# Loading the second head group in the first stage, pacing the scatters by the exponentials, and issuing the rows of the maxima from ScalarE

### Which function is being tuned?

```python
mod = silu(c) @ wmod                       # sa, ca, ga, sb, cb, gb per batch
h = layernorm(x) * (1 + ca) + sa
q, k, v = rotary(h @ qkv_w + qkv_b)        # 16 heads of 16; v is not rotated
attn = softmax(where(causal, q @ k.T / 4, -inf))
x = x + ga * ((attn @ v) @ out_w + out_b)
h = layernorm(x) * (1 + cb) + sb
tidx, w = route(h)                         # sigmoid scores + bias, 2 of 4 groups, top 4 of 16
y = sum_e combine[:, e] * (silu(h @ w1[e].T) * (h @ w3[e].T)) @ w2[e].T
y = y + (silu(h @ ws1.T) * (h @ ws3.T)) @ ws2.T
x = x + gb * y
```

### Which lines change?

Four things change. The 20 loads of group 1 are issued in chunks 8 to 13 of the first stage instead of at the start of attention; to free their place in QO and KO, `r` has one buffer instead of two and other tiles of the first stage move. The maxima keep a lead of 160 plus 4 per step from step 0 on, where they had none up to step 10 and then caught up by step 36. Each scatter waits on GpSimd for the exponential that stands before it in the order, and the pump of the first half's routing and scatters runs at 0.9 items a step from group 12 on, where it ran at 0.7 in group 12 and 1.7 after. The four DMAs that carry the rows of the maxima are issued from ScalarE's queue, up to two steps after the transpose, instead of from GpSimd's.

```diff
--- before.py
+++ after.py
@@ -125,7 +125,11 @@
     u(("bank1",))
     u(("bank7",))
 
+    rows, attending = [], False
+
     def unit(name, *at):
+        if name == "nturn":
+            rows.append([1 if attending else 0, ("nrows", *at)])
         if name in ("max", "nturn", "o_proj", "o_turn", "o_logits", "cnt"):
             u(name, *at)
         o(name, *at)
@@ -157,6 +161,13 @@
                     unit(*x[1])
 
     turns = []
+
+    def send_rows():
+        for x in list(rows):
+            x[0] -= 1
+            if x[0] < 0:
+                rows.remove(x)
+                o(*x[1])
 
     def between(c, k):
         if c + 1 < 16:
@@ -189,6 +200,7 @@
                     o("qk", c, m, f)
                     fill(c)
                 between(c, 4 * z + m % 2)
+                send_rows()
             for half in (0, 1):
                 o("rot", c, z, half)
                 if half == 0:
@@ -205,6 +217,9 @@
             o("loadv", 0)
             early.extend(max_items(0))
             total = len(early)
+        if 8 <= c < 14:
+            for part in range((c - 8) * NL // 6, (c - 7) * NL // 6):
+                o("loadg", 1, part)
     o("hi", 15)
     o("lo", 14)
     o("lo", 15)
@@ -212,6 +227,8 @@
         maximum(early.pop(0))
     while turns:
         unit(*turns.pop(0)[1])
+    send_rows()
+    attending = True
 
     o("attend")
     u.banks = [4, 5, 6]
@@ -290,8 +307,6 @@
 
     part0 = chain(route(0), scatter(0))
     proj = [project(b) for b in range(4)]
-    for part in range(NL):
-        o("loadg", 1, part)
     mu = [item for g in range(1, 16) for item in max_items(g)]
     done = 0
 
@@ -320,8 +335,8 @@
             if g % 4 == 3:
                 pumps.append([proj[g // 4], -8.0, 2])
             if g >= 8:
-                pumps.append([part0, 0.0, 0.7 if g == 12 else 1.7 if g > 12 else 1.4])
-        want = min(len(mu), max(160 * max(0, n - 10) // 26, 0) if n < 37 else 160 + 4 * (n - 36))
+                pumps.append([part0, 0.0, 0.9 if g >= 12 else 1.4])
+        want = min(len(mu), 160 + 4 * (n - 36))
         quota = (want - done) // 2 * 2
         at = done
         ahead = order[n + 1] if n + 1 < len(order) else None
@@ -515,39 +533,42 @@
 
         set2 = 2 * 4 * T * 2
         pools = [Arena(nc, nh_end, qo_at), Arena(nc, v_at + 16 * 68 * 4, int(nc.sbuf_usable_end))]
-        late_pools = [Arena(nc, qo_at, qo_at + set2), Arena(nc, ko_at, ko_at + set2)]
+        one = 4 * T * 2
+        late_pools = [Arena(nc, qo_at + one, qo_at + set2), Arena(nc, ko_at + one, ko_at + set2)]
 
         def A_(name, shape, dt, pools=pools):
             size = (int(np.prod(shape[1:])) * (2 if dt == BF16 else 4) + 31) // 32 * 32
             pool = next(p for p in [*pools, *late_pools] if p.at + size <= p.end)
             return pool(name, shape, dt)
 
-        pt = [A_(f"pt{w}", [128, 3, 4, 512], BF16, late_pools) for w in range(PT_)]
-        vst = A_("vst", [128, 2, 4, 4, 68], F32, late_pools)
-        wm_s = A_("wm_s", [128, 2, 1536], F32)
+        pt = [A_(f"pt{w}", [128, 3, 4, 512], BF16, late_pools if w < 2 else pools) for w in range(PT_)]
+        ta = A_("ta", [128, 2, 512], F32, late_pools)
+        tb = A_("tb", [128, 2, 512], F32, late_pools)
+        r_at = next(p.at for p in pools if p.at + 8192 <= p.end)
+        r = A_("r", [128, 4, 512], F32)
+        pe_at = next(p.at for p in pools if p.at + 16384 <= p.end)
+        pe_ = A_("pe_", [128, 2, 4, 512], F32)
+        wm_s = nc.alloc_sbuf_tensor_at("wm_s", [128, 2, 1536], F32, offset=pe_at)
+        graw = nc.alloc_sbuf_tensor_at("graw", [4, 4, 256], F32, offset=pe_at + 12288)
+        gneg = nc.alloc_sbuf_tensor_at("gneg", [4, 2, 256], F32, offset=r_at)
+        gsg = nc.alloc_sbuf_tensor_at("gsg", [4, 2, 256], F32, offset=r_at + 2048)
+        vst = A_("vst", [128, 2, 4, 4, 68], F32)
+        xt = A_("xt", [128, XT, 4, 256], F32)
+        xn = A_("xn", [128, 2, 4, 256], F32)
+        hT = A_("hT", [128, 2, 2, 512], F32)
+        rC = A_("rC", [128, T], F32)
+        rS = A_("rS", [128, T], F32)
         cT_s = A_("cT_s", [128, 2, 4], F32)
         ce = A_("ce", [128, 2, 4], F32)
         cd = A_("cd", [128, 2, 4], F32)
         cr = A_("cr", [128, 2, 4], F32)
         sc = A_("sc", [128, 2, 4], F32)
         cons = A_("cons", [128, 2, 128], F32)
-        graw = A_("graw", [4, 4, 256], F32)
-        gneg = A_("gneg", [4, 2, 256], F32)
-        gsg = A_("gsg", [4, 2, 256], F32)
         wqk_s = A_("wqk_s", [128, 2, 512], F32)
         wv_s = A_("wv_s", [128, 2, 256], F32)
         bqk_s = A_("bqk_s", [128, 4], F32)
         bv_s = A_("bv_s", [128, 2], F32)
         bvB = A_("bvB", [128, 2, 128], F32)
-        r = A_("r", [128, 2, 4, 512], F32)
-        pe_ = A_("pe_", [128, 2, 4, 512], F32)
-        rC = A_("rC", [128, T], F32)
-        rS = A_("rS", [128, T], F32)
-        xt = A_("xt", [128, XT, 4, 256], F32)
-        xn = A_("xn", [128, 2, 4, 256], F32)
-        hT = A_("hT", [128, 2, 2, 512], F32)
-        ta = A_("ta", [128, 2, 512], F32)
-        tb = A_("tb", [128, 2, 512], F32)
         st6 = A_("st6", [128, 2, 4, 6], F32)
         mv = A_("mv", [128, 2, 4, 2], F32)
         ve = A_("ve", [128, 2, 4], F32)
@@ -628,7 +649,11 @@
         yg_n = 0
         yg_slot, yg_done = {}, {}
         n_yg = [0] * YG
+        n_exp, scat_exp = 0, {}
         for name, *at in o.items:
+            n_exp += name == "exp"
+            if name == "scat":
+                scat_exp[tuple(at)] = n_exp - 1
             if name == "exp" and diag(at[1]):
                 n_cut += 1
                 o.nth["cut"][tuple(at)] = n_cut
@@ -1593,12 +1618,14 @@
                     q.wait_ge(s["rsum"], 4 * c + 4)
                     if c >= PT_:
                         q.wait_ge(s[f"w_p{w}"], w_done[c - PT_])
-                    act.activation(pt[w][:, 0], r[:, c % 2], ACT.Copy).then_inc(s["p_hi"], 1)
+                    act.activation(pt[w][:, 0], r[:, :, :], ACT.Copy).then_inc(s["p_hi"], 1)
                 elif name == "lo":
                     (c,) = at
                     q.wait_ge(s["p_rest"], c + 1)
                     act.activation(pt[c % PT_][:, 1], pe_[:, c % 2], ACT.Copy).then_inc(s["p_mid"], 1)
                 elif name == "attend":
+                    for k in (0, 1):
+                        q.wait_ge(s[f"w_v{k}"], 8 * 16)
                     q.wait_ge(s["rsum"], 64)
                     q.wait_ge(s["rot"], 64)
                     q.wait_ge(s["xn"], 16)
@@ -1614,12 +1641,25 @@
                     if before is not None:
                         q.wait_ge(s["pv"], o.n("pv", *before))
                     act.activation(P[:, pbuf(g, i, p), :, 0:n], PB[:, 2 * p:2 * p + 2, 0:n], ACT.Exp, scale=0.25).then_inc(s["exp"], 1)
+                elif name == "nrows":
+                    g, p = at
+                    k3 = (g + 2) % 3
+                    q.wait_ge(s["nl"], o.n("nturn", g, p))
+                    q.wait_ge(s[f"l_g{k3}"], 16 * NL * (g // 3 + 1))
+                    for j in (0, 1):
+                        for k in (0, 1):
+                            row = (96, 32)[j] + k
+                            act.dma_start(QO[row:row + 1, k3, 2 * p + j, :].rearrange("o (t q) -> o t q", q=128),
+                                          nh[16 * j:16 * j + 16, p, k, :]).then_inc(s[f"w_nm{p}"], 16)
                 elif name == "oc":
                     b, gi, c = at
                     n = 4 * (4 * b + gi) + c
                     q.wait_ge(s["pv"], o.n("pv", 4 * b + gi, STEPS.index((c, 4 * c + 3))))
                     if n >= OS:
                         q.wait_ge(*packed[n - OS])
+                    else:
+                        for w in range(PT_):
+                            q.wait_ge(s[f"w_p{w}"], n_w[w])
                     act.activation(osb[:, n % OS], PB[:, 7, :], ACT.Copy).then_inc(s["oc"], 1)
                 elif name == "o_turn":
                     b, t = at
@@ -1716,32 +1756,26 @@
                 elif name == "rot":
                     c, z, half = at
                     q.wait_ge(s["rot"], 4 * c + 2 * z + half + 1)
-                    if c >= 2:
-                        q.wait_ge(s["p_rest"], c - 1)
-                    pool.tensor_tensor(r[:, c % 2, 2 * z + half, :], ta[:, half], tb[:, half],
+                    if c:
+                        q.wait_ge(s["p_rest"], c)
+                    else:
+                        q.wait_ge(s["gate"], 8)
+                    pool.tensor_tensor(r[:, 2 * z + half, :], ta[:, half], tb[:, half],
                                        (ALU.subtract, ALU.add)[half]).then_inc(s["rsum"], 1)
                 elif name == "hi":
                     (c,) = at
                     q.wait_ge(s["p_hi"], c + 1)
                     q.wait_ge(s["rsum"], 4 * c + 4)
+                    q.wait_ge(s["m_gate"], 1)
+                    q.wait_ge(s["w_mod"], 16)
                     if c >= 2:
                         q.wait_ge(*lo_done[c - 2])
```

(13 more changed lines are left out.)

### What did one profiled run look like?

The page is one execution under the profiler, slowest core; times in us unless marked ns, Lnnn a source line. Parts: engine busy times, 40 slices in busy tenths (PEclk is TensorE's granted clock), DMA queues, the critical chain, the costliest instruction groups (busy, mean ns, idle before and its releaser), DMA issues.

```text
span 3323.3 us, 61013 instructions
## 1 busy us (share of the span) xinstructions
PE 2940.9 (88%) x22500; PEld 1617.6 (49%) x22500; DVE 2242.5 (67%) x5047; ACT 1782.1 (54%) x2736; POOL 1316.6 (40%) x1685
## 2 busy tenths in 40 slices
PE   7888699999999999899989878788877899999886
PEld 4433133334333334333333222227867788999775
DVE  7787398888888888999978656313921125555455
ACT  3322457666566665566555445565644555666222
POOL 6855111224422245221357556343045523441355
PEclk9989799999999999999989888899988999999898
DMA  4833513222322223212324433144355545664455
GB/s 163 207 108 94 113 40 63 61 66 67 86 62 54 54 69 102 49 31 60 76 92 125 108 88 95 54 135 140 93 166 164 169 136 163 178 183 139 143 175 152
DMA packets 290690, 359.05 MB, mean 108 GB/s; under 512 B 65404, under 2 KB 243212, under 8 KB 290140
## 3 DMA queue, kind: packets, MB, share of 16 engines
q1 hardware_dynamic: 259516, 279.94, 31.1%
q0 software_dynamic: 30208, 71.87, 7.2%
q10 hardware_dynamic: 672, 3.34, 0.4%
HBM read 206.25 MB, written 139.21 MB: 104 GB/s over the span
## 4 chain that ended last, share of the span: by engine, by line
PE 54%; DVE 11%; ACT 10%; issue 7%; another core or an unknown queue 3%; POOL 2%; DMA 1%; SPq 1%; DVEq 0%; ACTq 0%; POOLq 0%
PE PB L1140 13%; ACT P L1616 9%; PE PB L1067 9%; PE PB L1156 9%; DVE mx L1435 7%; PE PB L1014 6%; PE PB L1037 6%; PE PB L1050 5%; PE PB L1125 2%; PE PB L1081 2%; PE PB L1104 1%; POOL x_slots L1811 1%; PE PB L1017 0%; POOL P L1763 0%
## 5 line engine op out<-in xcount | busy, mean ns | idle before, releaser
L1435 DVE TENSOR_REDUCE mx<-PB 128x1 f32<-128x512 f32 (+3 forms) x2560 | 1405.7, 603 | 289.8 <-PE PB L1014 145.3
L1616 ACT ACTIVATE P<-PB 128x1024 f32<-128x1024 f32 (+3 forms) x1280 | 1100.0, 894 | 747.9 <-PE PB L1050 705.3
L1014 PE MATMUL PB<-KO,QO 64*128 64x512 bf16 (+3 forms) x2560 | 775.1, 358 | 80.9 <-DVE mx L1435 54.5
L1067 PE MATMUL PB<-P,V 128*17 128x512 f32 (+3 forms) x5120 | 610.5, 549 | 15.8 <-POOL P L1763 15.8
L1037 PE MATMUL PB<-QO,KO 64*128 64x512 bf16 (+3 forms) x2560 | 547.9, 358 | 56.4 <-ACT P L1616 30.6
L1050 PE MATMUL PB<-QO,KO 34*128 34x512 bf16 (+3 forms) x2560 | 539.0, 356 | 47.7 <-remote 38.3
L1014 PEld LDWEIGHTS PB<-KO,QO 64*128 64x128 bf16 x2560 | 203.8, 94 | 761.6 <-DVE mx L1435 542.7
L1546 DVE TENSOR_TENSOR haT<-sl,PB 64x128 f32<-64x128 f32 x350 | 101.5, 290 | 559.6 <-ACT sl L1695 383.2
L1140 PE MATMUL PB<-xT,ws 128*128 128x128 f32 x3432 | 446.6, 281 | 16.3 <-issue 9.6
L1763 POOL TENSOR_SCALAR_AFFINE_SELECT P<-P 128x256 f32<-128x256 f32 x512 | 207.5, 415 | 601.6 <-ACT P L1616 597.4
L1140 PEld LDWEIGHTS PB<-xT,ws 128*128 128x128 f32 x3432 | 420.3, 198 | 20.5 <-issue 11.7
(11 more groups left out here) (179 smaller groups left out, 3317.0 us busy)
## 6 DMA issues: line engine op xcount, KB each, us to landing
xq<-x_slots SPq DMA_DIRECT2D x286, 128.0 KB
qk_parts<-pt SPq DMA_DIRECT2D x192, 128.0 KB, 2.4
KO<-qk_parts SPq DMA_DIRECT2D x192, 128.0 KB, 3.9
y_slots<-yo SPq DMA_DIRECT2D x191, 128.0 KB
QO<-qk_parts SPq DMA_DIRECT2D x64, 256.0 KB, 3.6
rden<-rden_rows SPq DMA_DIRECT2D x256, 64.0 KB
y_slots<-mx SPq DMA_DIRECT2D x95, 128.0 KB
v_rows<-vst SPq DMA_DIRECT2D x16, 544.0 KB, 3.4
```

What stands on the lines that cost most here:

```text
L1014: mm = pe.matmul(PB[:, bank, 0:n], QO[half, k3, j, 128 * t:128 * t + 128], KO[half, k3, j, 512 * kc:512 * kc + n], start=True, stop=True)
L1067: mm = pe.matmul(PB[32 * j:32 * j + 17, 7, c0:512], V[:, g % 2, kt, 17 * j:17 * j + 17], P[:, pbuf(g, i, j // 2), j % 2, 0:n], start=kt == ...
L1435: dve.tensor_reduce(mx[:, j, t, kc:kc + 1], PB[:, u.bank[item], 0:n], AX.X, ALU.max).then_inc(s["mx"], 1)
L1616: act.activation(P[:, pbuf(g, i, p), :, 0:n], PB[:, 2 * p:2 * p + 2, 0:n], ACT.Exp, scale=0.25).then_inc(s["exp"], 1)
```

### How long did it take before?

| what | value |
|---|---|
| time, median of 3 runs | 3322.41 us (3317.51 to 3326.74) |
| time of the profiled execution | 3325.06 us |
| its span | 3323.3 us |
| mean granted TensorE clock | 0.946 |
| TensorE busy | 2940.9 us, 88% of the span |
| VectorE busy | 2242.5 us, 67% |
| ScalarE busy | 1782.1 us, 54% |
| GpSimd busy | 1316.6 us, 40% |
| exponentials on ScalarE (L1616) | 1100.0 us, 1280 of them |
| longest wait of TensorE from 300 to 425 us | 14.8 us, L1014 for the load KO<-qk_parts |
| scatters issued in 1711 to 1839, 1839 to 1990, 1990 to 2128 us | 16, 62, 50 |
| share of the chain that ended last, "another core or an unknown queue" | 3% of the span |

### Faster or slower?

The kernel now needs 2.8% less time.

The kernel after takes 3229.64 us (median of four runs, 3219.34 to 3235.85) against 3319.96 us: a ratio of 0.9719, 95% interval 0.9699 to 0.9739. That is 90 us less, and 3 us from the forecast. The profiled execution took 3233.9 us, its span is 3232.2 us and its mean granted TensorE clock 0.961.

A forecast was written before the change was run, and what follows sets the result against it. TensorE was taken to bound attention's steady part. The terms -40 - 79 + 5 + 4 + 12 gave -98 us; with some 9 us kept back the forecast was 3233 us, range 3195 to 3288.

The forecast's parts named there:

- the 9 us kept back: Whole kernel: some 9 us held back from the summed gain of 98 us, for stalls of single scatters.
- Where the lost time lay: Attention, 1839 to 1990 and 1990 to 2128 us: 151 and 138 us expected to become 106 and 104, minus 79.
- Runs of scatters, not their number, stall TensorE: Late attention: scatters tied to their steps, some 34 per group, form no runs; the two long stretches lose 79 us.
- the number as its strongest rival: Attention: stalls follow scatter count, also in the last group; with full-length ScalarE issues and first-stage delay, 3340 us; slower 0.03.
- ScalarE's issues: Attention: four row issues cost ScalarE 1.7 us, some 30 times; idle time hides most, 0.4 us each gives plus 12.
- The start of attention: First 37 steps of attention: 142 us fall to some 102 with group 1 loaded and its maxima even, minus 40.
- The first stage: Before attention: keeps its pace, since GpSimd already does the work freeing the single buffer before its refill, 0.
- The last group plus 5: Last group of attention: plus 5 us, as scatters tied to their steps now fall there too.
- the experts plus 4: Behind attention, ahead of the first expert loads: a few scatters left over cost plus 4 us.

### Why was the prediction right?

The prediction gave 3233 us in a range of 3195 to 3288; the kernel took 3229.64 us against 3319.96 us. The main cause of the gain is the pacing of the scatters, by a wait for an exponential and a lower rate. The two groups that held most scatters went from 148.6 and 141.2 us to 103.7 and 105.0 us, 81 us less. Some 75 of these are the pacing: with the rows of the maxima issued by GpSimd again the two took 106.7 and 108.0 us. The second cause is the early load of group 1 with its even maxima, 36 us in the trace and 31 us of the whole kernel when both were put back (3261.04 us).

That the forecast came within 3 us is in part luck. The sum of the terms was 98 us, the two profiled executions differ by 91.1 us, and the 9 us kept back stood for stalls that did not come.

- **Where the lost time lay.** The prediction read it from the stretches in which TensorE was busy for 115 of 151 and 113 of 138 us at clock 0.84 and 0.86, beside groups at full clock. It held. The group with the longest stall, cut between the same events, is the first line in the kernel before and the second in the kernel after:

```profile
1837.00:1985.00 148.00, 112.57 (x927) 37.01 (x924) 89.81 (x170) 69.73 (x84) 79.56 (x104) 0.84 0.39 104
1813.00:1917.00 104.00, 99.46 (x936) 35.38 (x935) 89.65 (x172) 69.79 (x85) 51.21 (x72) 1.00 0.43 106
```

Of the 44 us by which it got shorter, 31 are idle time of TensorE (35.4 us of 148 before, 4.5 us of 104 after). The other 13 are its busy time, 112.6 to 99.5 us: nearly the same matmuls at clock 1.00, the level of 2.4 GHz, and no longer at 0.84, where part of the time was at 1.2 GHz (0.53 over the 20 us of the longest stall). The Trainium skill's page "TensorE: Matmul & The Clock Gate", section "What's actually happening", says that the throttled level is the default and that activity releases it; the trace agrees, with the granted clock at 1.00 where TensorE's idle time fell from 35.4 to 4.5 us.

- **Runs of scatters, not their number, stall TensorE.** This was the step that the prediction leaned on, with the number as its strongest rival. It held in attention: with 34 and 35 scatters in two groups but without their wait, and so with runs of up to 11, the groups took 124.1 and 119.8 us. With 35 and 35 scatters and the wait they took 103.7 and 105.0 us. Whole kernels: 3269.91 against 3229.64 us. What the runs added is that the wait alone would not do. On the old kernel, at 1.7 items a step, it let runs of up to 7 form and gave 42 us (3278.27 us). In the two groups the lower rate (with the rows on ScalarE's queue) gave 46 us, the wait alone 41 us, and all together 81 us, where the prediction had 79. The unnamed waits, 38.3 us in total before, 14.5 and 12.5 us with one of the two and none with both, are the part of this that the trace puts down to the stalls; the rest is other idle time and the clock.
- **The rows leaving GpSimd's queue did not end the stalls.** With the rows issued by GpSimd again the kernel took 3227.55 us, the same within the measurement, and TensorE had no wait for the releaser that the trace can't name.
- **ScalarE's issues, sized at plus 12 us (0.4 for each of some 30 times four issues).** Here the sum came right by luck. The eleven groups from 1 to 12 grew by 11.7 us, 1216.4 to 1228.1. With the rows back on GpSimd they still took 1223.1 us, 6.7 more than before, which is not explained. That leaves 5 us for ScalarE's issues and not 12, and perhaps only 1.4: the kernel without the scatters' wait, the same program up to there, took 1224.5 us. In the late groups ScalarE's queue saved TensorE 11.8 us of waiting for rows that GpSimd issued behind its scatters and other work, which the prediction didn't name. The Trainium skill's page "DMA: Bandwidth & Descriptors", section "Issuing engines are not separate DMA queues", says that DMAs from several engines end on the same 16 DMA engines, and that starting them from several engines saves sequencer time only. On the total the runs agree: it did not change (3229.64 us from ScalarE, 3227.55 us from GpSimd).
- **The start of attention, sized at minus 40 us.** 36.4 us in the trace, since TensorE's 14.8 us wait for the load and the catch-up at a low clock went. The granted clock over this stretch rose only to 0.93: TensorE still stands idle for 10 us at the hand-over, the clock is 0.50 in the first 10 us of attention and 0.72 in the next, and 1.00 behind them.
- **The first stage, sized at 0.** It ended at 341.2 us, before at 341.3.
- **The last group plus 5, the experts plus 4.** Attention's last part, now with 36 scatters where it had none, grew from 109.1 to 114.9 us. The first expert transpose came 15 us after the end of attention where it had come 2 us after it, and the expert stage was 8.0 us longer in the profiled execution. But in the two other kernels that paced the scatters alike (rows on GpSimd, and group 1 loaded late) it took 1087.7 and 1086.1 us, as before (1087.4 us). A cost there is not resolved.
- **The 9 us kept back for stalls of single scatters** had nothing behind them: with runs of at most 3 the wait for the unnamed releaser is gone. The sum without them was 3224 us, 5 us below the measured time.

### What carries over to other kernels?

Where an engine issues software DMAs ahead of everything else, look at how they lie in time, not only at their share: 113 scatters of 0.96 us in two groups, about 108 us of GpSimd's time, cost some 75 us as they lay, in runs of up to 20. Tie each to an event of the pipeline that it runs beside, and keep the average rate so low that few steps get two of them; either alone gave about half. And where two stretches do nearly the same work in 101 and 148 us, compare their busy time, clock and unnamed waits before looking for work to remove.

### What did the runs show of the hardware?

In attention, while GpSimd issued indirect DMAs back to back, one every 1.27 us, the other engines stood idle for a releaser that the trace can't name. In the kernel before, during and just behind a run of 20 that was issued from 1928.7 to 1952.8 us, TensorE was idle for 11.65 us ahead of its second score matmul, VectorE for 10.49 us and ScalarE for 16.64 us:

```profile
1950.85 0.56 DVE L1435 TENSOR_REDUCE mx<-PB 128x1 f32<-128x384 f32 x1 [10.49 <-remote]
1952.97 0.61 PE L1050 MATMUL PB<-QO,KO 34*128 34x512 bf16 x1 [11.65 <-remote]
1957.30 1.02 ACT L1616 ACTIVATE P<-PB 128x1024 f32<-128x1024 f32 x1 [16.64 <-remote]
```

In that run, windows of the kernel before give TensorE 5.41 us busy of 20 at clock 0.53, near the level of 1.2 GHz:

```profile
1936.00:1956.00 20.00, 5.41 (x24) 1.27 (x24) 1.94 (x3) 2.05 (x2) 13.47 (x15) 0.53 0.33 111
1956.00:1976.00 20.00, 18.29 (x143) 4.92 (x143) 15.17 (x28) 12.74 (x14) 2.24 (x2) 0.88 0.12 35
```

The second line is the stretch behind the run: TensorE at once at 18.29 of 20 us. The longest such idle time of TensorE was 5.63 and 4.92 us in the two runs of 11 without the wait, and 0.8 to 3.4 us in the four runs of 7 with it alone; runs of at most 3 had none. The length of a run is not all: two runs of 9 in the kernel before had under 1 us. The DMA engines were busy for 0.33 of the time in the run and for 0.43 in the paced stretch that had no stall, so their mean load alone does not explain it. What it is that a run holds up was not tried and stays open.

Nor does a run stall TensorE everywhere. In the expert stage of the kernel after, GpSimd issues 16 indirect DMAs back to back from 2333.7 to 2352.8 us. There TensorE has no wait for the unnamed releaser, but ScalarE has one of 8.77 us:

```profile
2357.08 0.38 ACT L1735 ACTIVATE sl<-PB 128x256 f32<-128x256 f32 x1 [8.77 <-remote]
```

No run paced the indirect DMAs of this stage, so what it would gain is not known.
